# Differential attention with a mixture of experts: GpSimd's order of work, and what the scratch copies of q and k hold

## The edit

GpSimd's slot now runs the four masks first, then the difference and the copy of v, then the gather and the scatter-add. In the tail the gather takes its indices straight from `token_i`, the scatter-add is issued without a wait for its landing, which is waited for one tile later, the additions of the projected rows are one tile earlier, and VectorE takes over the second scaling. In DRAM each of the three parts of q and k is kept once; a ring is filled by twelve loads instead of four, those of q repeating a part over one to three blocks. A part is stored by two DMAs instead of three with repeats, once all three parts are there. For the new row order ScalarE makes a reordered copy of the weights of q and k in the front part. In the diff, `HD` is 8, `ROWS` 64, `KC` 2, `P` 128, `T` 512 and `B` 4; VectorE's and ScalarE's waits on `stacked` change in the same way as SyncE's and are left out.

```diff
     VW = VD + 1
-    Q_IN = (slice(0, 3), slice(3, 5), slice(5, 6))
-    K_IN = (slice(1, 6, 2), slice(0, 5, 4), slice(2, 3))
+    BLOCKS = ((0, 3), (3 * HD, 2), (5 * HD, 1))
...
     def scratch(name, shape, dtype):
         return nc.dram_tensor(name, shape, dtype).ap()
-    q_stack = scratch("q_stack", [2, B * NH, HD, GROUPS, T], BF16)
-    k_stack = scratch("k_stack", [2, B * NH, HD, GROUPS, T], BF16)
+    q_stack = scratch("q_stack", [2, B * HG, 2, HD, 3, 2, T], BF16)
+    k_stack = scratch("k_stack", [2, B * HG, 2, HD, 3, 2, T], BF16)
     xn_rows = scratch("xn_rows", [N + P, D], F32)
     slot_rows = scratch("slot_rows", [P * (NT + 1), 2], F32)
     sums = scratch("sums", [N + P, D], F32)
...
         xnT = early(2 * KC * T).rearrange("p (r k n) -> p r k n", r=2, k=KC)
         wqk = early(KC * 2 * D).rearrange("p (k n) -> p k n", k=KC)
+        wqk_heads = early(KC * 2 * D).rearrange("p (k f n) -> p k f n", k=KC, f=4)
         wvg = early(KC * (D + NE)).rearrange("p (k n) -> p k n", k=KC)
         rest = early(2 * T).rearrange("p (r n) -> p r n", r=2)
         parts = early(4 * 3 * T, BF16).rearrange("p (r c n) -> p r c n", r=4, c=3)
...
                 if not (isinstance(i, int) and 4 * i + r < 4):
                     sp.wait_ge(exp_done, NB * (4 * i + r - 3))
-                def heads(stack, s):
-                    return row(stack[r % 2].rearrange("(g s j) d c n -> s g (d c) j n", s=2, j=2)[s],
-                               2 * i + r // 2)
                 for s in range(2):
-                    rows = slice(ROWS * s, ROWS * s + STACK)
-                    sp.dma_start(q_ring[rows, r, :, :], heads(q_stack, s)).then_inc(unit_in[r], 16)
-                    sp.dma_start(k_ring[rows, r, :, :], heads(k_stack, s)).then_inc(unit_in[r], 16)
+                    q_rows, k_rows = [row(stack[r % 2], 2 * i + r // 2)[s].rearrange("d c j n -> d c (j n)")
+                                      for stack in (q_stack, k_stack)]
+                    for c, (at, count) in enumerate(BLOCKS):
+                        rows = slice(ROWS * s + at, ROWS * s + at + count * HD)
+                        sp.dma_start(q_ring[rows, r, :, :].rearrange("p j n -> p (j n)"),
+                                     q_rows[:, c:c + 1].to_broadcast([HD, count, 2 * T])).then_inc(unit_in[r], 16)
+                        sp.dma_start(k_ring[rows, r, :, :].rearrange("p j n -> p (j n)"),
+                                     k_rows[:, 0:count]).then_inc(unit_in[r], 16)
             def put_max(i, r):
                 sp.wait_ge(mT_done, 4 * i + r + 1)
...
             n = 0
             for b in range(B):
                 for f in range(4):
-                    stack = (q_stack, k_stack)[f % 2][f // 2][b * NH:(b + 1) * NH]
-                    stack = stack.rearrange("h d g n -> (h d) g n")
-                    for c, ready in enumerate((part0, part1, part2)):
-                        sp.wait_ge(ready, n + 1)
-                        to = stack[:, (Q_IN, K_IN)[f % 2][c]]
-                        sp.dma_start(to, parts[:, n % 4, c, :].unsqueeze(1).to_broadcast(list(to.shape))
-                                     ).then_inc(stacked[n % 4], 16)
+                    stack = (q_stack, k_stack)[f % 2][f // 2][b * HG:(b + 1) * HG]
+                    sp.wait_ge(part2, n + 1)
+                    for j in range(2):
+                        sp.dma_start(stack[:, :, :, :, j].rearrange("g s d c n -> (g s d) c n"),
+                                     parts[ROWS * j:ROWS * (j + 1), n % 4, :, :]).then_inc(stacked[n % 4], 16)
                     n += 1
                 if b == 1:
                     for k in range(4):
-                        sp.wait_ge(stacked[k], 16 * 3 * 2)
+                        sp.wait_ge(stacked[k], 16 * 2 * 2)
                     sp.wait_ge(minus_in, 16 * 8)
                     for u in range(3):
                         load(0, u)
...
             sp.wait_ge(bias_parts, 1)
             sp.dma_start(bias_rows.rearrange("c e n -> e c n"), bias_p[0:NE]).then_inc(bias_saved, 16)
             for k in range(4):
-                sp.wait_ge(stacked[k], 16 * 3 * B)
+                sp.wait_ge(stacked[k], 16 * 2 * B)
             def slot(i, r):
                 if in_head(i) and r == 0:
...
                 pool.tensor_tensor(column(ssq, i + 0)[:, :, r // 2, :].unsqueeze(3), sq[:, :, :, 0:1],
                                    sq[:, :, :, 1:2], ALU.add).then_inc(ssq_done, 1)
+            def gather_rows(tokens, q):
+                pool.indirect_dma_start(out=xg[:, q, :], out_offset=None, in_=xn_rows,
+                                        in_offset=bass.IndirectOffsetOnAxis(ap=tokens, axis=0)
+                                        ).then_inc(gathered[q], 16)
             def gather(j, r):
                 if not (isinstance(j, int) and j < 2):
                     pool.wait_ge(xT_ps, j - 1)
                 ix.done(pool.tensor_copy(idx[:, r, :], column(token_i[:, :].unsqueeze(2), j)))
                 ix.wait()
                 pool.sem_inc(pool_on, 1)
-                pool.indirect_dma_start(out=xg[:, r % 2, :], out_offset=None, in_=xn_rows,
-                                        in_offset=bass.IndirectOffsetOnAxis(ap=idx[:, r, :], axis=0)
-                                        ).then_inc(gathered[r % 2], 16)
+                gather_rows(idx[:, r, :], r % 2)
+            def scatter_add(tokens, q):
+                pool.indirect_dma_start(out=sums, out_offset=bass.IndirectOffsetOnAxis(
+                    ap=tokens, axis=0), in_=ybuf[:, q, :], in_offset=None,
+                    compute_op=ALU.add).then_inc(added, 16)
             def add_rows(j, r):
                 pool.wait_ge(y_ready, j + 2)
                 pool.sem_inc(pool_on, 1)
-                pool.indirect_dma_start(out=sums, out_offset=bass.IndirectOffsetOnAxis(
-                    ap=idx[:, r, :], axis=0), in_=ybuf[:, r % 2, :], in_offset=None,
-                    compute_op=ALU.add).then_inc(added, 16)
+                scatter_add(idx[:, r, :], r % 2)
                 pool.wait_ge(added, 16 * j + 16)
                 pool.sem_inc(rows_free, 1)
...
                     pool.wait_ge(sums_in, 16 * 2)
                     gather(0, 0)
                     gather(1, 1)
-                if not in_head(i):
-                    gather(tile_of(i, r) + 3, (r + 3) % 4)
+                for v in range(KB):
+                    mask(i, r, v)
+                    if in_head(i) and r < 3:
+                        scatter_slots(2)
                 if r % 2 == 0 and not (in_head(i) and r == 0):
                     difference(i + (r - 2) // 4, (r - 1) % 4)
                 if r % 2 == 0 and not (in_tail(i) and r == 2):
...
                         pool.sem_inc(pool_on, 1)
                     g = 2 * i + r // 2 + 1
                     pool.tensor_copy(v_unit[:, (r // 2 + 1) % 2, :, :, 0:VW], column(v_all, g)).then_inc(v_ready, 1)
-                for v in range(KB):
-                    mask(i, r, v)
-                    if in_head(i) and r < 3:
-                        scatter_slots(2)
                 if in_head(i) and r == 3:
                     gather(2, 2)
                 if not in_head(i):
+                    gather(tile_of(i, r) + 3, (r + 3) % 4)
                     add_rows(tile_of(i, r), r)
             unit_loop(pool, slot)
             pr.before, pr.n = 8 * (LAST + 1) - 4, 0
             ix.before, ix.n = 4 * (LAST + 1), 0
             for j in TAIL_TILES:
-                r = j % 4
                 if j + 3 < NT:
-                    gather(j + 3, (j + 3) % 4)
+                    pool.wait_ge(xT_ps, j + 2)
+                    gather_rows(token_i[:, j + 3:j + 4], (j + 3) % 2)
                 if j == TAIL_TILES[0]:
                     difference(LAST, 3)
-                if j == TAIL_TILES[1]:
-                    for b in range(B):
-                        pool.wait_ge(norms_ready, b + 1)
-                        scale_pair(pool, b, 1).then_inc(dn_ready[1], 1)
-                add_rows(j, r)
-                b = j - TAIL_TILES[5]
+                if j > TAIL_TILES[0]:
+                    pool.wait_ge(added, 16 * j)
+                    pool.sem_inc(rows_free, 1)
+                b = j - TAIL_TILES[4]
                 if 0 <= b < B:
                     pool.wait_ge(proj_read, KB * (b + 1))
                     pool.dma_start(sums[b * T:(b + 1) * T].rearrange("(t p) d -> p t d", p=P),
                                    proj_rows[:, b * KB:(b + 1) * KB, :], accum_op=ALU.add).then_inc(proj_added, 16)
                     pool.wait_ge(proj_added, 16 * (b + 1))
+                pool.wait_ge(y_ready, j + 2)
+                scatter_add(token_i[:, j:j + 1], j % 2)
         @block.scalar
         def _(act):
...
                     act.activation(xnT[:, b % 2, k, :], bank[k][:, :], ACT.Copy).then_inc(xnT_ready, 1)
             deviations(0)
+            act.wait_ge(w_in, W_IN)
+            for k in range(KC):
+                for j in range(2):
```

(16 more changed lines are left out.)

## The computation

```python
xn = _layernorm(x)
q1, k1, q2, k2, v = split(xn @ Wqkv)            # 16 heads, 8, 8, 8, 8 and 16 wide
A1 = causal_sdpa(q1, k1, v)
A2 = causal_sdpa(q2, k2, v)
diff = A1 - lam * A2
diff = (1.0 - LAMBDA_INIT) * diff / sqrt(mean(diff * diff, -1) + EPS)
attn = diff.transpose(0, 2, 1, 3).reshape(Bx, Tx, Cfull) @ Wproj

topv, topi = top_k(softmax(xn @ Wg + bg), 2)     # 8 experts
h = gelu(xn @ W1 + b1); h = gelu(h @ W2 + b2); eo = h @ W3 + b3
ffn = sum over the two chosen experts of topv * eo
return x + attn + ffn
```

## Where the time went without the edit

| | before |
|---|---|
| median of three executions | 778.85 us |
| the profiled execution, own time | 783.63 us |
| its span in the profile | 781.8 us |
| busy: TensorE, VectorE, ScalarE, GpSimd | 637.3, 377.7, 378.3, 310.3 us |
| mean granted TensorE clock | 0.899 |
| TensorE busy from 162 to 645 us (the loop) | 437.75 us of 483 |
| TensorE busy from 645 to 782 us (the tail) | 101.36 us of 137 |
| DMA moved | 113.87 MB in 80780 packets |

### One profiled run, no edit

How to read it: one execution, slowest core, us unless ns; L and a number is a source line. 1 busy time by engine, 2 the same in 40 slices (tenths; PEclk the granted TensorE clock), 3 DMA queues, 4 the chain that set the end, 5 groups by cost and what they waited for, 6 DMA issues and landing times.

```text
span 781.8 us, 16815 instructions
## 1 busy us (share of the span) xinstructions
PE 637.3 (82%) x4894; PEld 440.3 (56%) x4895; DVE 377.7 (48%) x1534; ACT 378.3 (48%) x782; POOL 310.3 (40%) x453
## 2 busy tenths in 40 slices
PE   2997246679798989889898899989988887799591
PEld 1553111247565757556566656656566567798590
DVE  4757725546545656455565645655555114122000
ACT  1431303347756657576566756667656643122120
POOL 6432276642434343443434344344443443322221
PEclk9998555579989999999999999999999999799887
DMA  5785783044536544453544546444463454356654
GB/s 169 251 258 198 251 297 69 23 128 113 154 88 193 135 119 117 121 157 111 176 121 115 132 121 184 128 122 122 121 174 109 106 138 156 100 174 177 159 109 128
DMA packets 80780, 113.87 MB, mean 146 GB/s; under 512 B 8219, under 2 KB 49147, under 8 KB 80662
## 3 DMA queue, kind: packets, MB, share of 16 engines
q1 hardware_dynamic: 68694, 100.58, 41.6%
q0 software_dynamic: 10944, 12.49, 10.1%
q10 hardware_dynamic: 1104, 0.32, 0.2%
HBM read 90.82 MB, written 26.43 MB: 150 GB/s over the span
## 4 chain that ended last, share of the span: by engine, by line
PE 49%; DMA 16%; POOL 11%; issue 10%; DVE 5%; ACT 4%; SPq 1%; POOLq 1%; ACTq 1%; DVEq 0%
PE bank L1095 11%; DMA sums<-ybuf,idx 10%; PE bank L1146 9%; PE bank L1163 8%; PE bank L1136 5%; PE bank L1056 4%; PE bank L1072 4%; ACT pt L716 3%; DMA xg<-xn_rows,idx 3%; POOL slot_rows L545 3%; PE bank L1177 2%; POOL pt L553 2%; POOL squares L569 2%; DMA sums<-x_all 2%; DVE masked_scores L806 1%
## 5 line engine op out<-in xcount | busy, mean ns | idle before, releaser
L806 DVE CUSTOM_DVE_ANT_0 masked_scores<-bank,mask_row 128x128 bf16<-128x128 f32 (+3 forms) x512 | 224.9, 486 | 110.6 <-PE bank L1056 110.3
L716 ACT ACTIVATE pt<-bank 128x512 f32<-128x512 f32 x320 | 173.7, 594 | 161.4 <-PE bank L1072 161.3
L1146 PE MATMUL bank<-hT,weights 128*128 128x128 f32 x1248 | 175.6, 291 | 0.0
L1146 PEld LDWEIGHTS bank<-hT,weights 128*128 128x128 f32 x1248 | 156.5, 200 | 21.0 <-issue 20.9
L588 POOL DMA_INDIRECT sums<-ybuf,idx x39 | 62.6, 1605 | 198.8 <-DVE ybuf L959 183.6
L1095 PE MATMUL bank<-pt,v_unit 128*32 128x512 f32 (+3 forms) x1024 | 95.3, 519 | 45.5 <-POOL pt L553 45.4
L726 ACT ACTIVATE hT<-bank,b12T 128x128 f32<-128x128 f32 x312 | 86.0, 379 | 80.4 <-PE bank L1146 74.4
L1095 PEld LDWEIGHTS bank<-pt,v_unit 128*32 128x32 f32 x1024 | 32.4, 123 | 99.2 <-POOL pt L553 59.6
L553 POOL TENSOR_SCALAR_AFFINE_SELECT pt<-pt 128x512 f32<-128x512 f32 x128 | 77.5, 638 | 15.5 <-ACT pt L716 15.4
L1072 PE MATMUL bank<-q_ring,k_ring 51*128 51x384 bf16 (+3 forms) x512 | 66.7, 320 | 20.1 <-ACT pt L716 17.7
L1136 PE MATMUL bank<-xT,weights 128*128 128x128 f32 x624 | 80.7, 283 | 0.0
(11 more groups left out here) (150 smaller groups left out, 610.5 us busy)
## 6 DMA issues: line engine op xcount, KB each, us to landing
weights<-in_L_ffn_W SPq DMA_DIRECT2D x39, 1024.0 KB, 6.7
weights<-in_L_ffn_W SPq DMA_DIRECT2D x47, 512.0 KB, 3.7
q_ring<-q_stack SPq DMA_DIRECT2D x64, 96.0 KB, 5.6
k_ring<-k_stack SPq DMA_DIRECT2D x64, 96.0 KB, 5.7
q_stack<-weights SPq DMA_DIRECT2D x8, 384.0 KB, 3.3
k_stack<-weights SPq DMA_DIRECT2D x8, 384.0 KB, 3.3
x_all<-in_L_attn_x SPq DMA_DIRECT2D x4, 512.0 KB, 8.3
q_stack<-weights SPq DMA_DIRECT2D x8, 256.0 KB, 3.3
```

Source lines behind the costliest of these rows:

```text
L716: act.activation(pt[:, g, s, :], B_BANKS[s][:, :], ACT.Exp, scale=SCALE).then_inc(exp_done, 1)
L806: ins = dve.tensor_tensor_reduce(out=masked_scores[:, s, at:at + w], in0=A_BANKS[s][:, at:at + w], in1=mask_row[:, T - w:T], scale=1.0, sc ...
L1146: mm = pe.matmul(L_BANKS[1][:, c * P:(c + 1) * P], w2_now[:, q, k * H + c * P:k * H + (c + 1) * P], hT[0][:, q, k, :], start=(k == 0), sto ...
```

## A guess before measuring

The prediction took TensorE to bound the loop of slots, waiting for GpSimd's masks in one slot of two. From 779 us it took 42 for the loop and 20 for the tail, added 8 for the front: 725 us, range 700 to 752.

## Timing with the edit

Change in run time: -4.4%.

Four executions of the changed kernel took 742.67, 745.27, 746.57 and 750.13 us, median 745.92 us, against 780.07 us (four executions) before: ratio 0.9563, 95% interval 0.9476 to 0.9650, so 34 us faster. The profiled execution took 742.67 us, its span 740.9 us.

A forecast was written before the change was run, and what follows sets the result against it.

The forecast's parts named there:

- the three terms: Whole kernel: 42 us gained in the loop of slots, 20 us gained behind the loop, 8 us lost before it.
- The loop's term: Loop of slots: masks run first end TensorE's waits for GpSimd and its slow values' matmuls; 58 us, counted as 42.
- The second term: Values' matmuls in every second slot: they go at the masks' pace, 4.04 us instead of 2.29; 1.75 us a pair.
- discount: Loop of slots: 58 us cut to 42, as stalls let ScalarE and VectorE catch up and other masks come just in time.
- The front, forecast at 8 us more: Before the slots: 24 more ring-load issues at 0.43 us, 10 us, less 3 for stores, plus 1 for ScalarE's copies.
- The tail, forecast at 20 us: After the slots: 12 us from additions and scatter-adds behind TensorE's last work, 8 us from gathers no longer waiting behind additions.
- The step that failed: End of the kernel: most of 757.63 to 769.38 us, taken to lie behind TensorE's last work, goes; 12 us.
- The way to the slower side: Slots: eight more ring issues, 3.4 us a slot, delay the maxima's rows; up to 100 us, 825 in all, thought unlikely.

## Afterwards

### Why the prediction was right in direction and range, and where it was not

The forecast was 725 us, 54 us faster, in a range of 700 to 752; the kernel took 745.92 us, 34 us faster. The direction and the main cause held. In the profiles the three terms measured 44 us of gain in the loop against 42 forecast, 13.5 in the tail against 20, and 17 of loss in the front against 8, together 41 us; the medians give 34, since the profiled execution of before lies 3.6 us above its median and that of after 3.3 below. The loop's term is near by luck, as below.

**The main cause.** Before, GpSimd ran the difference, its squares and a copy of v, about 3.6 us in every second slot, between a scatter-add's landing and the masks that TensorE's values' matmuls need. With only the masks moved ahead of them, the kernel took 741.74 us against 779.38 (ratio 0.952, 0.947 to 0.957), and the loop fell from 462.7 to 415.8 us. That one move by itself makes as much as the whole change gained.

**The loop: the wait was read rightly, the slow matmuls were not.** The prediction took 2.4 us of waiting and 1.75 us of values' matmuls at the pace of the masks for each of 14 pairs of slots, 58 us, and then discounted that to 42 for ScalarE, VectorE and masks that come just in time. The wait was 31.5 us in 13 slots and went entirely. The second term had the wrong mechanism and size: masks at the same pace left the values' matmuls at 2.40 us where the granted clock was 1.00, and at 4.04 us where it was 0.58. The clock was lower in eight of the 13 slots, each time behind such a wait, and the slow matmuls cost 12.7 us in all, not 24.5. Wait and slow matmuls together are 44 us, and the move of the masks alone took 47 us out of the loop, so nothing was left to discount; an overcount and a discount with no ground in the runs happened to meet.

**What the prediction did not cost: the gather's new place.** Behind the masks the gather is issued when SyncE has just issued weights and rings. With GpSimd's new order alone it landed after 6.1 us instead of 2.8, and TensorE waited 12.6 us for it. That kernel took 758.25 us, 16.5 us more than with the gather left first, 15.6 us of it in the loop. The prediction costed what left the path and not what moved into other traffic. In the full change only 3.4 us of that wait are left, and its loop is 13 us shorter than with the new order alone. Cutting the old loads into twelve did not do it (the loop 437.6 us, the wait 16.0 us). That leaves the way the changed kernel fills its rings, rows of 2 KB instead of 1 KB above all, as the likely helper; that is argued by elimination, not shown.

The Trainium skill, "DMA: Bandwidth & Descriptors", section "Issuing engines are not separate DMA queues", says that DMAs started by different engines run on the same 16 DMA engines and interleave. The trace agrees: a gather of GpSimd's more than doubles its landing time beside SyncE's loads, at a DMA share of 0.98 against 0.18.

**The front, forecast at 8 us more: 15 us to the first scatter, 17 us to the fourth slot.** The prediction took 24 more ring loads at 0.43 us, less some 3 us for the stores, plus 1 us for ScalarE's copies. It mis-sized two of these. The 36 loads of the new form took SyncE 21.4 us, 0.59 us each, where twelve had taken 6.7: 14.6 us. And fewer, smaller stores saved nothing up to the loads, which began at 43.7 us in both kernels, so ScalarE's copies cost nothing visible either. With the loads of the second and third unit moved behind later stores, the fourth slot's values came at 167.3 us as before the change, and the four executions took 721 to 739 us. With the old loads cut into twelve a ring and nothing else in the front touched, 9.7 us were lost, 7.8 of them in the queue. So the cause is SyncE's queue, not ScalarE's copies or the later stores.

The same section of the Trainium skill's "DMA: Bandwidth & Descriptors" calls the sequencer's time to start a DMA usually small beside the DMA itself. For one DMA the trace agrees: the store behind the ring loads took 0.60 us to issue and 2.78 us more to land. But 36 issues in a row stood on the path with 21.4 us.

**The tail, forecast at 20 us: 13.5 us in the profile, 14 us with the tail alone (765.11 us, ratio 0.985, 0.977 to 0.993).** The step that failed is where the time lay. The prediction took the stretch from 757.6 to 769.4 us to lie behind TensorE's last work, 12 us to be had there, and 8 us from gathers that come earlier. TensorE's last expert matmuls ended at 766.3 us; what followed them shrank only from 15.5 to 13.4 us. The gain, 11.3 us, came ahead of their end. TensorE's waits for gathers fell there (15.1 us from 645 us on, against 7.0 from 610 us on after), but part of that came back as other waits: its idle time fell by 3.4 us, and 7.9 us are shorter busy time for the same matmuls, at a granted clock of 0.95 instead of 0.91. The waits for landings are not gone: an addition of projected rows still holds up the next scatter-add and gather, 9.6 us in one place of the changed kernel.

**The way to the slower side** was that eight more ring issues a slot would come ahead of the maxima's rows that the next scores need, up to 100 us. It did not come to pass, but its margin went. SyncE's queue waited for ScalarE's copy of the maxima 8.9 us a slot before (213.0 us in 24), and 1.4 us after (37.0 in 26). Most of the slack that made it unlikely is used. The queue's own waits, 200 to 600 us, before and then after:

```profile
SPq L387 <- ACT mT L720: 213.0, 24, 13.7
```

```profile
SPq L391 <- ACT mT L733: 37.0, 26, 10.2
```

**The parts by themselves.** Alone, GpSimd's order gives 21 us, the tail 14, and the scratch copies with their loads cost 13, together 22 us; the change gave 34. The profiled spans do add up: 28 and 18 us less and 4 more than before make 42 us, against 41 for the change. The gap of 12 us between the medians is about what four such intervals leave open together, and no run shows that the parts help each other.

### What to carry to other kernels

On an engine that works in program order, put first what the bounding engine waits for, and behind it what nobody waits for; here moving four masks ahead of a difference was worth 38 us of 779. When the bounding engine slows down behind a wait, read its granted clock before putting the slow stretch down to its producer's pace. Where the moved work is a DMA, look at what else is in flight at its new place: its landing time is part of the price. Before cutting one load into several, multiply the issues by their time on the queue and see what waits behind them in that queue; in a stretch without slack, issue only the loads that are needed next.

### What the runs showed of the hardware

- The issue of a ring load on SyncE, in the chain of the kernel after: 0.70 us for 24 rows of q from eight source rows repeated, 0.47 us for 24 rows of k read straight, 0.69 and 0.67 us for 16 rows, 0.46 and 0.29 us for eight. Before, a load of 48 rows took mostly 0.43 us. So loads of 16 and 24 rows cost more to issue than one of 48 had; only the eight rows of k, with none repeated, were clearly cheaper. The same cut into 24, 16 and 8 rows, but of the old copies with rows of 1 KB, took 0.30 to 0.42 us each, one 1.10. Two of the pairs in the chain of the kernel after:

```profile
47.40 0.70 SPq L383
...
48.14 0.47 SPq L385
...
50.09 0.46 SPq L383
...
50.59 0.30 SPq L385
```

- TensorE's granted clock over the loop was in the mean 0.96 of the full 2.4 GHz with the waits for the masks, and 1.00 without them. It stood at the lower of its two levels, 1.2 GHz, for part or all of the values' matmuls behind eight of the 13 waits, so removed waits also shortened the busy time. The length of a wait alone did not decide it: the clock stayed at 1.00 behind waits of 1.82, 2.57 and 3.01 us and fell behind one of 1.85 us. The Trainium skill, "TensorE: Matmul & The Clock Gate", Part 1 on the clock gate, says that the throttled state is the default and that activity releases it; the trace agrees: in one slot the granted clock was 0.58 behind the wait, and 1.00 again over the matmuls that followed (286.4 to 290.0 us).
- An addition of projected rows into DRAM took between 6 and 10.7 us to land in the kernel after, the slowest with two loads of the experts' weights issued just behind it.
